# Adding a residual in other stages and copying a slot's weights aside, in an early-fusion model with routed experts

## The chip, the cores and the metric

The kernel runs on one core of a Trainium2 chip. The metric is the device time of one execution in microseconds (us), as the median of three runs: 3856.27 us before the change (3849.01 to 3858.05).

## The reference, cut to what matters

Sixteen images of 224 x 224 and sixteen texts of 77 tokens go through one layer. There are 807 tokens of 192 numbers for each sample: 1 class token, 729 patches and the text. The kernel works on 840 rows for each sample, 13,440 in all.

```python
h = concat([tokenise(x), txt], axis=1)       # 16 x 807 x 192
# block
x  = layernorm(h)
x2 = x + mixer(rmsnorm(x, norm1))            # conv, silu, a recurrence over time, gate
ff = gelu(rmsnorm(x2, norm2) @ ff_w1 + ff_b1) @ ff_w2 + ff_b2
h2 = h + (x2 + ff)                           # h2 of the kernel
# routed experts
x3 = layernorm(h2)
# softmax over 8 gates, the top 2 of them, a place in the expert's buffer for each
z  = rmsnorm(buf) * norm_e                   # rows gathered by expert
y  = buf + (silu(z @ w_gate) * (z @ w_up)) @ w_2     # 512 hidden
out = h2 + sum over the two experts of weight * y
```

What matters here: h2 is a sum of four parts, the down product of the feed-forward, x2, h and the vector ff_b2 (b2 in the kernel). x2 is known at the end of the mixer, h at the start of the block.

## The kernel before

**Stages.** The program runs six stages one after another: tokenizer (0 to 247 us of the profiled execution), normalise (247 to 466), step_kernels (466 to 786), mixer (786 to 1985), feed_forward (1985 to 2720, its last groups included) and experts (to the end). Each is a block with one program for each engine; the engines wait for each other by semaphores. Between stages, rows lie in DRAM: h_rows (h), x_rows and x_t (x and its transpose), x2_rows, slots (rows in the order of their experts).

**Order within a stage.** A stage's engine program is a list of (lag, function): in time slot s, each engine calls its functions in the order of the list, a function with lag l on group s - l. `turns` writes this for groups (normalise and feed_forward: 28 groups of 4 x 120 rows), `mixer_turns` for the 112 tiles of 120 rows, `expert_turns` for the 64 expert slots of 512 rows, eight for each expert. Most buffers are double, index p. A wait on done(n - 2) is a wait until the buffer's last use, two groups ago, is over. `settle` adds to a semaphore that nobody waits for; it costs no operation of the engine.

**normalise.** SP loads h (load, waiting until centred of two groups ago is over). VectorE takes the statistics (stats, L328 to L333). GpSimd makes the scale factors in scales (L364 to L369), six operations of 120 x 4 numbers that wait for one another. VectorE makes x from h (centred, L341, four operations of 120 x 192). Order on VectorE in a slot: centred of the group before, stats, params_kept.

**mixer.** Each tile takes five slots. SP loads x (load_x, to the tile xin). VectorE's order in a slot is written by hand in `slot`: two taps of conv (L934, L937), output of four tiles ago (L996: x2 = the out product + xin), sums (L948), kernel_by (L966: the scores, once TensorE has them, by the kernel of the recurrence), the third tap, unit (L955), the fourth tap, then skipped_in, gating and new_state. GpSimd's norms (a power, L814 and L817) run between sums and unit. ScalarE stores x2 (store, last in its order).

**feed_forward.** SP loads x2 and h (load, L1201 and L1202). GpSimd's scale makes the factor of the rmsnorm (L1226, L1227), and then, behind it in the same function, the residual:

```python
link(eng.tensor_tensor(hx[:, p, :, :], x2[:, p, :, :], h[:, p, :, :], ALU.add))            # L1231
eng.tensor_tensor(hx[:, p, :, :], hx[:, p, :, :], b2[...].to_broadcast(...), ALU.add)      # L1232
```

total on VectorE (L1347) adds hx to the down product. The layer norm, the gates, the choice of the two experts (second, base, places: L1409 to L1425) and the weights (L1445) are small operations of VectorE that follow; then GpSimd scatters the rows to slots (L1264). ScalarE makes gelu (L1306), for which the down matmuls of TensorE wait (L1486 is the wait ahead of them; L1496 are the matmuls).

**experts.** A row of slots has EX = 4 numbers ahead of its 192: where the answer goes, two weights, and the expert's number that chooses between them. For each slot u, SP loads four tiles of 128 such rows (load, L1637 and L1638). TensorE transposes them (turned, L1763), multiplies (up, L1774 to L1779, ten matmuls of 512 columns for each of four parts; down, L1790). VectorE casts the transposed tiles (kept, L1730 and the helper of L122), multiplies gate and up (product, L1740, behind silu of ScalarE, L1709) and makes the weight and the place of each row (weights, L1747 to L1751). weights reads the four numbers in the tile z itself:

```python
eng.wait_ge(e["freed"], done(u - 2))                                  # the scatter of u - 2 is over
eng.scalar_tensor_tensor(weight[:, p, :], z[:, p, :, 3], first[:, bass.ds(x, 1)], z[:, p, :, 2], ...)
eng.tensor_tensor(to[:, p, :], z[:, p, :, 0], trash[:, :], ALU.max)
eng.tensor_tensor(weight[:, p, :], weight[:, p, :], z[:, p, :, 1], ALU.add).then_inc(e["to"], 1)
```

load(u) writes the buffer that slot u - 2 used, so it waits for z_mm(u - 2), the transposes, and to(u - 2), the weights. In slot s, VectorE runs kept(s), product(s - 1), weights(s - 1); TensorE runs turned(s), up(s - 1), down(s - 2). ScalarE scales the answers by weight (answer, L1717). GpSimd adds them to the output by indirect DMA (scatter, L1689, three slots behind), and in three slots of each expert prepares the next one: scaled and the load of w2 (L1647), split, fetch.

Of the kernel before, what the change touches and what calls it, by code (L numbers as in the profile page):

```python
# [16 lines left out]
ALU = mybir.AluOpType  # L17
# [3 lines left out]
B = 16  # L21
# [42 lines left out]
def done(n):  # L64


    return n + 1 + AHEAD
# [57 lines left out]
class Space:  # L125
# [5 lines left out]

    def phase(self):
        return ExitStack()
# [17 lines left out]
def tokenizer(nc, sp, blocks, tok_w, tok_b, cls, pos, txt, h_rows, slots):  # L151


    with sp.phase() as ctx:
# [23 lines left out]
        s_const, s_zero, s_zout = sp.sem("tk_const"), sp.sem("tk_zero"), sp.sem("tk_zeroed")  # L178
# [5 lines left out]
        with nc.Block() as block:  # L184
# [53 lines left out]
            def _(eng):  # L238
                eng.wait_ge(s_const, 16 * 10)
# [15 lines left out]
            def _(eng):  # L255
                eng.wait_ge(s_const, 16 * 10)
# [22 lines left out]
def normalise(nc, sp, c, h_rows, w_in, norm1, x_rows, xt, params):  # L279

    with sp.phase() as ctx:
# [4 lines left out]
        h = sp.sb(ctx, "nm_h", [L, 2, GT4, D])  # L286
        st = sp.sb(ctx, "nm_st", [L, 2, GT4, 6])
# [8 lines left out]
        s_const, s_w = sp.sem("nm_const"), sp.sem("nm_w")  # L296
# [6 lines left out]
        s_link, s_glink = sp.sem("nm_link"), sp.sem("nm_glink")  # L303

        with nc.Block() as block:
            @block.sync
            def _(eng):
                start_counts(eng, *s_sx, *s_sxt, *s_sp, s_x, s_xr, s_tp, s_xt, s_pt, s_pp)
                eng.dma_start(ident[:, :], c["ident"]).then_inc(s_const, 16)
                eng.dma_start(wp[:, :, :], w_in[:, 2 * DI:2 * DI + 2 * H].rearrange("(k p) n -> p k n", p=K2)).then_inc(s_const, 16)  # L310
                eng.dma_start(n1[:, :], norm1).then_inc(s_const, 16)

                def load(g, p, i):
# [3 lines left out]
                turns(eng, NG, [(0, load)])  # L317

            @block.vector
            def _(eng):  # L320
                eng.wait_ge(s_const, 48)
# [31 lines left out]
            def _(eng):  # L353
# [17 lines left out]
                turns(eng, NG, [(0, scales)])  # L371
# [69 lines left out]
def step_kernels(nc, sp, c, params, kern_rows, steps):  # L441
# [5 lines left out]
    with sp.phase() as ctx:  # L447
# [27 lines left out]
        s_const, s_par, s_mem = sem("const"), sem("par"), sem("mem")  # L475
# [7 lines left out]
        with nc.Block() as block:  # L483
# [106 lines left out]
            def _(eng):  # L590
                eng.wait_ge(s_const, 16)
# [69 lines left out]
def mixer(nc, sp, c, x_rows, xt, kern_rows, steps, x2_rows):  # L661
# [8 lines left out]
    with sp.phase() as ctx:  # L670
# [3 lines left out]
        def sem(name):  # L674
# [19 lines left out]
        xin = sb("xin", [L, 2, D])  # L694
        vb = sb("vb", [128, 2, 3, 3 + L])
# [25 lines left out]
        s_const, s_w, s_mem = sem("const"), sem("w"), sem("mem")  # L721
# [3 lines left out]
        s_store = [sem("store0"), sem("store1")]  # L725
        s_conv_part = sem("conv_part")
        names = ("vmm", "gmm", "vtaken", "halo_in", "halo_out", "conv", "silu", "bcmm", "ut", "sq", "u", "gate",
                 "rs", "rn", "bcn", "br", "cr", "tb", "tr", "cm", "crt", "smm", "m", "ymm", "stmm", "st",
                 "ud", "gsum", "gy", "gyt_mm", "gyt", "omm", "x2", "rlink")
# [9 lines left out]
        with nc.Block() as block:  # L739
            @block.sync  # L740
            def _(eng):
                start_counts(eng, *s_store, s_kern, *e.values())
# [33 lines left out]
            def _(eng):  # L776
# [6 lines left out]
                eng.wait_ge(s_const, 16 * 10)  # L783
# [63 lines left out]
            def _(eng):  # L847

                eng.wait_ge(s_const, 16 * 10)
# [55 lines left out]
                def store(ci, b, p, i):  # L905
                    k = ci * B + b
                    eng.wait_ge(e["x2"], done(k))
                    eng.dma_start(tile(x2_rows, ci, b), x2[:, p, :]).then_inc(s_store[p], 16)

                mixer_turns(eng, in_order((2, squares), (2, inputs), (1, silu), (2, masked), (2, unit_c), (0, values),  # L910
                                          (3, gated), (0, gates), (4, store)))
                for p in range(2):
                    eng.wait_ge(s_store[p], AHEAD + 16 * (NT // 2))

            @block.vector
            def _(eng):
                eng.wait_ge(s_const, 16 * 10)
# [73 lines left out]
                def output(ci, b, p, i):  # L991
                    k = ci * B + b
                    eng.wait_ge(e["omm"], done(k))
                    eng.wait_ge(s_xin[p], 16 * i + 16)
                    eng.wait_ge(s_store[p], AHEAD + 16 * i)
                    eng.tensor_tensor(x2[:, p, :], b_st[0:L, 0:D], xin[:, p, :], ALU.add).then_inc(e["x2"], 1)  # L996

                def slot(tile):
# [6 lines left out]
                    other(2, sums)  # L1005
                    other(3, kernel_by)
# [10 lines left out]
            def _(eng):  # L1017
                eng.wait_ge(s_const, 16 * 10)
# [92 lines left out]
def feed_forward(nc, sp, c, x2_rows, h_rows, slots, out):  # L1111
# [4 lines left out]
    with sp.phase() as ctx:  # L1116
# [11 lines left out]
        b2 = sb("b2", [L, D])  # L1128
# [9 lines left out]
        h = sb("h", [L, 2, GT4, D])  # L1138
        hx = sb("hx", [L, 2, GT4, D])
# [35 lines left out]
        s_const, s_w, s_mem = sem("const"), sem("w"), sem("mem")  # L1175
# [6 lines left out]
        names = ("ss", "r", "xr", "xt_mm", "xt_head", "xt", "up", "gelu", "down", "hx", "h2", "stats", "q", "x3", "x3t_mm", "x3t",  # L1182
# [3 lines left out]
        with nc.Block() as block:  # L1186
            @block.sync
            def _(eng):
# [7 lines left out]
                eng.dma_start(b2[:, :], c["ff_b2"].rearrange("(o d) -> o d", o=1).to_broadcast([L, D])).then_inc(s_const, 16)  # L1196

                def load(g, p, i):
                    eng.wait_ge(e["xr"], done(g - 2))
                    eng.wait_ge(e["hx"], done(g - 2))  # L1200
                    eng.dma_start(x2[:, p, :, :], row_tiles(x2_rows, g)).then_inc(s_in[p], 16)  # L1201
                    eng.dma_start(h[:, p, :, :], row_tiles(h_rows, g)).then_inc(s_in[p], 16)  # L1202
# [10 lines left out]
            def _(eng):  # L1213
# [4 lines left out]
                eng.wait_ge(s_const, 16 * 12)  # L1218

                def scale(g, p, i):  # L1220

                    link = chain(eng, s_scale, 2 * g, settled=sp.settled)
# [50 lines left out]
            def _(eng):  # L1273
# [42 lines left out]
                eng.wait_ge(s_const, 16 * 12)  # L1316
# [3 lines left out]
            def _(eng):  # L1320
                eng.wait_ge(s_const, 16 * 12)
# [19 lines left out]
                def total(g, p, i):  # L1341
                    eng.wait_ge(e["hx"], done(g))
                    eng.wait_ge(e["base"], done(g - 4))
                    settle(eng, sp.settled)
                    for j in range(2):
                        eng.wait_ge(e["down"], done(2 * g + j))
                        ins = eng.tensor_tensor(of(h2, g)[:, 2 * j:2 * j + 2, :], bank[4 + j][0:L, 0:2 * D].rearrange("t (j d) -> t j d", j=2),  # L1347
                                                hx[:, p, 2 * j:2 * j + 2, :], ALU.add)
# [110 lines left out]
            def _(eng):  # L1459
                eng.wait_ge(s_const, 16 * 12)  # L1460
# [116 lines left out]
def experts(nc, sp, c, slots, out):  # L1577
# [7 lines left out]
    with sp.phase() as ctx:  # L1585
# [15 lines left out]
        trash = sb("trash", [128, NJ])  # L1601
        to = sb("to", [128, 2, NJ], I32)
# [11 lines left out]
        s_const = sem("const")  # L1614
# [5 lines left out]
        names = ("w", "z_mm", "zt", "gu", "silu", "h", "down", "ans", "to", "freed")  # L1620
# [5 lines left out]
        with nc.Block() as block:  # L1626
            @block.sync
            def _(eng):
# [96 lines left out]
            def _(eng):  # L1725
                def kept(u, p, i, x, px):
                    eng.wait_ge(e["z_mm"], done(u))
# [14 lines left out]
                def weights(u, p, i, x, px):  # L1742

                    eng.wait_ge(s_in[p], 32 * i + 32)
                    eng.wait_ge(e["freed"], done(u - 2))
                    settle(eng, sp.settled)
                    eng.scalar_tensor_tensor(weight[:, p, :], z[:, p, :, 3], first[:, bass.ds(x, 1)], z[:, p, :, 2],  # L1747
                                             ALU.is_equal, ALU.mult).then_inc(s_tlink, 1)
                    eng.tensor_tensor(to[:, p, :], z[:, p, :, 0], trash[:, :], ALU.max)
                    eng.wait_ge(s_tlink, u + 1)  # L1750
                    eng.tensor_tensor(weight[:, p, :], weight[:, p, :], z[:, p, :, 1], ALU.add).then_inc(e["to"], 1)  # L1751

                eng.wait_ge(s_const, 48)
# [3 lines left out]
            def _(eng):  # L1757
# [37 lines left out]
                eng.wait_ge(s_const, 48)  # L1795
# [4 lines left out]
def program(nc, a, out, upto=9, keep="Internal"):  # L1800
    with ExitStack() as outer:
# [6 lines left out]
        x2_rows = rows("x2_rows", N)  # L1808
# [6 lines left out]
        normalise(nc, sp, a, h_rows, a["w_in"], a["norm1"], x_rows, xt, params)  # L1815
# [3 lines left out]
        with ExitStack() as ctx:  # L1819
            steps = Steps(sp, ctx)  # L1820
            step_kernels(nc, sp, a, params, kern_rows, steps)
            mixer(nc, sp, a, x_rows, xt, kern_rows, steps, x2_rows)
        if upto < 4:
            return
        feed_forward(nc, sp, a, x2_rows, h_rows, slots, out)
# [73 lines left out]
```

## Time and profile before

| | before |
|---|---|
| median of three runs | 3856.27 us |
| profiled execution, its own time | 3861.86 us |
| its span, first to last instruction | 3860.1 us |
| mean granted TensorE clock (share of full speed) | 0.897 |
| TensorE matmul busy (PE) | 3230.6 us, 84% |
| TensorE weight load busy (PEld) | 2661.3 us, 69% |
| VectorE busy (DVE) | 2050.4 us, 53% |
| GpSimd busy (POOL) | 1843.4 us, 48% |
| ScalarE busy (ACT) | 1158.6 us, 30% |

Engines in the rows: PE is TensorE's matmul, PEld its weight load, DVE VectorE, ACT ScalarE, POOL GpSimd, SP the engine that issues most loads. L12 is line 12 of the kernel. In a row of a group or an instruction, "out<-in" are the names of the buffers (mx_ mixer, ff_ feed-forward, ex_ experts, nm_ normalise) followed by shapes; an idle time stands in square brackets or behind the bar, with what ended it behind "<-". Shares over the whole span mix stages with different limits.

### The profile page before, as it was taken

Reading aid. Unit: us, or ns where it says so; the run is one execution under the profiler, and the core shown is the slowest. Engines: PE = TensorE matmul, PEld = TensorE weight load, DVE = VectorE, ACT = ScalarE, POOL = GpSimd, SP = SyncE. Lnnn points to the kernel's source line nnn. Section 1 sums busy time; section 2 is a strip of 40 time slices with the busy share of each in tenths; the row PEclk is TensorE's granted clock in tenths of the full one; section 3 lists DMA queues with packets and bytes.
Section 4 is the critical chain, followed back from the end, with each engine's and each line's share of the span. In section 5 each row is a group of like instructions: output and inputs, shape, how many; then the busy total and the mean of one; then the engine's idle time right before and its main releaser. Section 6 shows DMA issues by size and latency. Waiting matters only on the chain. (4 is left out here: it accounts for less than half of the span.)

```text
span 3860.1 us, 65494 instructions
## 1 busy us (share of the span) xinstructions
PE 3230.6 (84%) x17514; PEld 2661.3 (69%) x17514; DVE 2050.4 (53%) x5837; ACT 1158.6 (30%) x3109; POOL 1843.4 (48%) x2331
## 2 busy tenths in 40 slices
PE   8966555469999999999969999994598899898997
PEld 8952144357777777777748888883487787787886
DVE  1124389947667676677734777775233333333332
ACT  0013332233443433433424444441122222222221
POOL 0014324445555555555534777776434544543533
PEclk9976665579999999999989999996799999999999
DMA  6545455432212122221121232222333333433333
GB/s 215 211 145 155 130 142 131 103 76 65 60 52 75 50 71 55 55 67 45 28 57 43 78 88 83 77 69 67 77 56 65 66 61 65 66 59 62 62 57 42
DMA packets 297616, 311.70 MB, mean 81 GB/s; under 512 B 81147, under 2 KB 264668, under 8 KB 296436
## 3 DMA queue, kind: packets, MB, share of 16 engines
q1 hardware_dynamic: 196355, 185.09, 18.8%
q0 software_dynamic: 51200, 57.00, 9.3%
q10 hardware_dynamic: 49937, 68.32, 5.1%
q8 instruction: 33, 0.54, 0.1%
q14 instruction: 91, 0.75, 0.1%
HBM read 149.19 MB, written 157.36 MB: 79 GB/s over the span
## 5 line engine op out<-in xcount | busy, mean ns | idle before, releaser
L1689 POOL DMA_INDIRECT out_rows<-ex_ans,ex_to x256 | 397.0, 1551 | 554.5 <-ACT ex_ans L1717 458.1
L1740 DVE TENSOR_TENSOR ex_ht<-ex_sil,ex_bank 128x512 f32<-128x512 f32 x256 | 176.0, 688 | 341.1 <-ACT ex_sil L1709 341.1
L1790 PE MATMUL ex_bank<-ex_w,ex_ht 128*128 128x192 f32 x2048 | 342.9, 326 | 0.0
L1709 ACT ACTIVATE ex_sil<-ex_bank 128x512 f32<-128x512 f32 x256 | 153.3, 599 | 629.5 <-PE ex_bank L1779 629.5
L1790 PEld LDWEIGHTS ex_bank<-ex_w,ex_ht 128*128 128x128 f32 x2048 | 336.0, 190 | 4.9
L1730 DVE CAST ex_zt_head<-ex_bank 128x512 fp32r<-128x512 f32 x128 | 82.4, 686 | 419.0 <-PE ex_bank L1763 419.0
L937 DVE SCALAR_TENSOR_TENSOR mx_cv<-mx_vb,mx_cw,mx_cv 128x120 f32<-128x120 f32 x1008 | 295.6, 346 | 0.0
L597 PE MATMUL kn_acc<-kn_ident,kn_ring 112*120 112x112 f32 x726 | 149.2, 376 | 166.8 <-DVE kn_ring L579 151.7
L1264 POOL DMA_INDIRECT slots<-ff_z,ff_sidx x224 | 227.6, 1016 | 116.5 <-issue 72.3
L817 POOL TENSOR_TENSOR mx_rn<-mx_rs,mx_half 120x12 f32<-120x12 f32 x112 | 257.8, 2302 | 21.1 <-POOL mx_rs L814 21.1
L597 PEld LDWEIGHTS kn_acc<-kn_ident,kn_ring 112*120 112x120 f32 x726 | 115.1, 202 | 201.3 <-DVE kn_ring L579 142.7
L1496 PE MATMUL ff_bank<-ff_w,ff_gt 128*120 128x192 f32 x1344 | 235.9, 338 | 0.0
L1496 PEld LDWEIGHTS ff_bank<-ff_w,ff_gt 128*120 128x120 f32 x1344 | 230.3, 192 | 0.0
L884 ACT ACTIVATE mx_vt<-mx_cv 128x360 f32<-128x360 f32 x112 | 56.4, 503 | 575.2 <-DVE mx_cv L937 575.2
L1774 PE MATMUL ex_bank<-ex_zt_rest,ex_w_low_head 128*128 128x512 f32 x512 | 209.8, 410 | 2.8 <-DVE ex_zt_rest L122 2.8
L966 DVE TENSOR_TENSOR mx_m<-mx_bank,st_kern 120x360 f32<-120x360 f32 x224 | 163.6, 770 | 87.3 <-PE mx_bank L1061 87.3
L509 POOL COPY kn_units<-kn_ring 112x12 f32<-112x12 f32 x120 | 117.7, 981 | 191.2 <-DVE kn_ring L579 191.2
L1763 PE MATMUL ex_bank<-ex_ident,ex_z 128*128 128x128 f32 x512 | 77.3, 299 | 154.0 <-DMA ex_z<-slots 151.2
L1037 PEld LDWEIGHTS mx_bank<-mx_xts,mx_wg 96*128 96x128 f32 x1344 | 170.9, 195 | 49.5 <-issue 24.2
L1775 PE MATMUL ex_bank<-ex_zt_head,ex_w_low_rest 128*128 128x512 f32 x512 | 203.6, 398 | 0.0
L1776 PE MATMUL ex_bank<-ex_zt_head,ex_w_low_head 128*128 128x512 f32 x512 | 203.2, 397 | 0.0
L1778 PE MATMUL ex_bank<-ex_zt_rest,ex_w_high 128*128 128x512 f32 x512 | 202.9, 396 | 0.0
(235 smaller groups left out, 7725.5 us busy)
## 6 DMA issues: line engine op xcount, KB each, us to landing
kern_rows<-st_kern SPq DMA_DIRECT2D x15, 2160.0 KB, 12.9
st_kern<-kern_rows SPq DMA_DIRECT2D x72, 450.0 KB, 4.0
slots<-tk_zeros ACTq DMA_DIRECT2D x8, 3136.0 KB, 11.3
ex_z<-slots SPq DMA_DIRECT2D x64, 392.0 KB, 3.6
nm_h<-h_rows SPq DMA_DIRECT2D x28, 360.0 KB, 4.2
x_rows<-nm_x ACTq DMA_DIRECT2D x28, 360.0 KB, 4.7
x_t<-nm_xts ACTq DMA_DIRECT2D x28, 360.0 KB, 5.1
mx_xts<-x_t SPq DMA_DIRECT2D x112, 90.0 KB, 2.4
```

Of the source, the lines that this page charges most:

```text
L597: ins = eng.transpose(acc[n % 2][0:L, 128 * h:128 * h + CB], src(h), ident[0:CB, 0:CB])
L817: eng.tensor_tensor(rn[:, p, :], rs[:, p, :], half[:, :], ALU.pow).then_inc(e["rn"], 1)
L937: ins = eng.scalar_tensor_tensor(cv[:, p, f, :], vb[:, p, f, tap:tap + L], cw[:, f, tap:tap + 1], cv[:, p, f, :], ALU.mult, ALU.add)
L1264: eng.indirect_dma_start(out=slots[:, :], out_offset=IndirectOffsetOnAxis(ap=sidx[:, p, k, j:j + 1], axis=0), in_=z[:, p, j, :], in_offset ...
L1496: ins = eng.matmul(o, gt[:, p, f, L * j:L * j + L], w2[:, f, :], start=(f == 0), stop=(f == NF - 1))
L1689: eng.indirect_dma_start(out=out[:, :], out_offset=IndirectOffsetOnAxis(ap=to[:, p, j:j + 1], axis=0), in_=ans[:, p, j, :], in_offset=None ...
L1740: eng.tensor_tensor(ht[:, p, f, :], sil[:, f % 2, :], bank[3 + 2 * (f % 2)][:, :], ALU.mult).then_inc(e["h"], 1)
L1774: eng.matmul(o, w_low[0][:, px, cols], zts[1][:, p, 0, :], start=True, stop=False)
L1775: eng.matmul(o, w_low[1][:, px, cols], zts[0][:, p, 0, :], start=False, stop=False)
L1776: eng.matmul(o, w_low[0][:, px, cols], zts[0][:, p, 0, :], start=False, stop=False)
L1778: eng.matmul(o, w_high[:, px, cols], zts[1][:, p, 1, :], start=False, stop=False)
L1790: ins = eng.matmul(o, ht[:, p, f, 128 * j:128 * j + 128], w2[:, px, f, :], start=(f == 0), stop=(f == NH - 1))
```

## The change

Two edits, and one of housekeeping.

The residual: normalise loads b2 once, and a new GpSimd function biased, behind scales, makes hb = h + b2, one add of 120 x 768 for each group. SP stores it to hb_rows (store_hb, two slots behind). load of normalise waits for biased too. In the mixer, SP loads a tile of hb behind that of x; a new VectorE function residual (between sums and kernel_by) makes hx = x2 + hb, and ScalarE stores it to hx_rows behind x2. In feed_forward, hx is loaded where h was, into four buffers, and both adds of GpSimd's scale go.

The experts: VectorE's kept first copies the four numbers of each row, 128 x 16 in all, to a tile extras; weights reads them there; load(u) waits for this copy of u - 2 instead of to(u - 2).

Housekeeping: the semaphores on which each stage counted the loads of its constants become one, with running counts (`sp.const`, `constants(n)`).

```diff
@@ normalise
                 def load(g, p, i):
                     eng.wait_ge(s_x, done(g - 2))
+                    eng.wait_ge(s_hb, done(g - 2))
                     eng.dma_start(h[:, p, :, :], row_tiles(h_rows, g)).then_inc(s_in[p], 16)
+                def store_hb(g, p, i):
+                    eng.wait_ge(s_hb, done(g))
+                    eng.dma_start(row_tiles(hb_rows, g), hb[:, p, :, :]).then_inc(s_shb[p], 16)
+                turns(eng, NG, [(0, load), (2, store_hb)])
...
+                def biased(g, p, i):
+                    eng.wait_ge(s_in[p], 16 * i + 16)
+                    eng.wait_ge(s_shb[p], AHEAD + 16 * i)
+                    settle(eng, sp.settled)
+                    eng.tensor_tensor(hb[:, p, :, :], h[:, p, :, :], b2[:, :].unsqueeze(1).to_broadcast([L, GT4, D]), ALU.add).then_inc(s_hb, 1)
+                turns(eng, NG, [(0, scales), (0, biased)])
@@ mixer
                     eng.dma_start(xin[:, p, :], tile(x_rows, ci, b)).then_inc(s_xin[p], 16)
+                    eng.wait_ge(e["hx"], done(k - 2))
+                    eng.dma_start(hb[:, p, :], tile(hb_rows, ci, b)).then_inc(s_hbin[p], 16)
...
                     eng.dma_start(tile(x2_rows, ci, b), x2[:, p, :]).then_inc(s_store[p], 16)
+                    eng.wait_ge(e["hx"], done(k))
+                    eng.dma_start(tile(hx_rows, ci, b), hx[:, p, :]).then_inc(s_shx[p], 16)
...
+                def residual(ci, b, p, i):
+                    k = ci * B + b
+                    eng.wait_ge(e["x2"], done(k))
+                    eng.wait_ge(s_hbin[p], 16 * i + 16)
+                    eng.wait_ge(s_shx[p], AHEAD + 16 * i)
+                    eng.tensor_tensor(hx[:, p, :], x2[:, p, :], hb[:, p, :], ALU.add).then_inc(e["hx"], 1)
...
                     other(2, sums)
+                    other(4, residual)
                     other(3, kernel_by)
@@ feed_forward
                     eng.dma_start(x2[:, p, :, :], row_tiles(x2_rows, g)).then_inc(s_in[p], 16)
-                    eng.dma_start(h[:, p, :, :], row_tiles(h_rows, g)).then_inc(s_in[p], 16)
+                    eng.wait_ge(e["h2"], done(g - 4))
+                    eng.dma_start(hx[:, bass.ds(g % 4, 1), :, :].rearrange("t o j d -> t (o j) d"), row_tiles(hx_rows, g)).then_inc(s_in[p], 16)
...
-                    eng.wait_ge(e["h2"], done(g - 2))
-                    eng.wait_ge(s_in[p], 32 * i + 32)
-                    settle(eng, sp.settled)
-                    link(eng.tensor_tensor(hx[:, p, :, :], x2[:, p, :, :], h[:, p, :, :], ALU.add))
-                    eng.tensor_tensor(hx[:, p, :, :], hx[:, p, :, :], b2[:, :].unsqueeze(1).to_broadcast([L, GT4, D]), ALU.add).then_inc(e["hx"], 1)
@@ experts
                 def load(u, p, i):
                     eng.wait_ge(e["z_mm"], done(u - 2))
-                    eng.wait_ge(e["to"], done(u - 2))
+                    eng.wait_ge(e["extras"], done(u - 2))
...
                 def kept(u, p, i, x, px):
+                    eng.wait_ge(s_in[p], 32 * i + 32)
+                    eng.wait_ge(e["to"], done(u - 2))
+                    eng.tensor_copy(extras[:, p, :, :], z[:, p, :, 0:EX]).then_inc(e["extras"], 1)
                     eng.wait_ge(e["z_mm"], done(u))
...
                 def weights(u, p, i, x, px):
-                    eng.wait_ge(s_in[p], 32 * i + 32)
+                    eng.wait_ge(e["extras"], done(u))
                     eng.wait_ge(e["freed"], done(u - 2))
...      # and z[:, p, :, n] in its three operations becomes extras[:, p, :, n]
```

## Rows read from the trace of the kernel before

**Rows 1.** Stages feed-forward and experts: window, us, engines' busy time (x instructions), PEclk, DMA share, GB/s.

```profile
1985.00:2672.00 687.00, 593.81 (x3356) 544.38 (x3356) 454.27 (x1963) 278.36 (x725) 459.21 (x541) 0.91 0.27 74
2737.00:3840.00 1103.00, 1004.07 (x5104) 879.62 (x5104) 365.71 (x697) 246.81 (x512) 495.31 (x325) 0.97 0.37 61
```

**Rows 2.** Waits of TensorE in the experts: idle us, times, longest.

```profile
PE ex_bank L1763 <- DMA ex_z<-slots: 97.4, 62, 8.0
```

**Rows 3.** Timeline of a plain expert slot: start, us, engine, line, [idle before, releaser].

```profile
2969.25 1.09 PE L1763 MATMUL ex_bank<-ex_ident,ex_z 128*128 128x128 f32 x8 [0.96 <-DMA ex_z<-slots]
...
2980.97 0.17 DVE L1751 TENSOR_TENSOR ex_weight<-ex_weight,ex_z 128x4 f32<-128x4 f32 x1
...
2985.61 1.09 PE L1763 MATMUL ex_bank<-ex_ident,ex_z 128*128 128x128 f32 x8 [0.97 <-DMA ex_z<-slots]
...
2986.86 1.29 DVE L1730 CAST ex_zt_head<-ex_bank 128x512 fp32r<-128x512 f32 x2 [5.72 <-PE ex_bank L1763]
```

**Rows 4.** Chain of waits, 3064 to 3084 us: start, us, link.

```profile
3065.63 8.15 DMA ex_z<-slots
...
3075.92 0.43 PE ex_bank L1774
...
3080.09 0.23 PE ex_bank L1774
```

**Rows 5.** Timeline at the same switch of experts.

```profile
3064.84 0.61 POOL L1647 DMA_DIRECT2D ex_w<-in_w  x1 [2.78 <-DMA out_rows<-ex_ans,ex_to]
...
3073.95 1.96 PE L1763 MATMUL ex_bank<-ex_ident,ex_z 128*128 128x128 f32 x8 [6.42 <-DMA ex_z<-slots]
```

**Rows 6.** Line 1747 by itself: ns of the shortest, median, longest.

```profile
L1747 DVE SCALAR_TENSOR_TENSOR ex_weight<-ex_z,ex_first x64: 217/218/1962, 2750.1 to 3830.2; 128x4 f32<-128x4 f32 x64
```

**Rows 7.** Timeline of the feed-forward, GpSimd and VectorE.

```profile
2117.15 1.01 POOL L1227 TENSOR_TENSOR ff_r<-ff_ss,ff_half 120x4 f32<-120x4 f32 x1 [0.19 <-POOL ff_ss L1226]
...
2118.13 1.83 POOL L1231 TENSOR_TENSOR ff_hx<-ff_x,ff_h 120x768 f32<-120x768 f32 x1
...
2120.14 1.83 POOL L1232 TENSOR_TENSOR ff_hx<-ff_hx,ff_b 120x768 f32<-120x768 f32 x1 [0.18 <-POOL ff_hx L1231]
...
2120.22 1.79 DVE L1425 COPY ff_z<-ff_small 120x4 f32<-120x4 f32 x1
```

**Rows 8.** Timeline of normalise, GpSimd and VectorE.

```profile
344.20 1.04 POOL L369 TENSOR_TENSOR nm_sc<-nm_sc,nm_half 120x4 f32<-120x4 f32 x1 [0.18 <-POOL nm_sc L368]
...
345.45 1.25 DVE L341 TENSOR_SCALAR nm_x<-nm_h,nm_mv,nm_sc 120x192 f32<-120x192 f32 x4 [3.85 <-POOL nm_sc L369]
...
348.63 0.23 POOL L364 TENSOR_SCALAR nm_sc<-nm_mv 120x4 f32<-120x4 f32 x1 [3.38 <-DVE nm_mv L333]
```

**Rows 9.** Timeline of the mixer, VectorE and GpSimd.

```profile
1414.93 0.36 DVE L996 TENSOR_TENSOR mx_x<-mx_bank,mx_xin 120x192 f32<-120x192 f32 x1 [0.52 <-PE mx_bank L1053]
...
1416.12 2.30 POOL L817 TENSOR_TENSOR mx_rn<-mx_rs,mx_half 120x12 f32<-120x12 f32 x1 [0.19 <-POOL mx_rs L814]
...
1416.20 1.46 DVE L966 TENSOR_TENSOR mx_m<-mx_bank,st_kern 120x360 f32<-120x360 f32 x2 [0.73 <-PE mx_bank L1061]
1417.58 0.84 DVE L937 SCALAR_TENSOR_TENSOR mx_cv<-mx_vb,mx_cw,mx_cv 128x120 f32<-128x120 f32 x3
```

**Rows 10.** Waits of VectorE in the mixer: idle us, times, longest.

```profile
DVE mx_m L966 <- PE mx_bank L1061: 87.3, 112, 1.0
```

**Rows 11.** Waits of TensorE and GpSimd in the feed-forward, in the same form.

```profile
PE ff_bank L1486 <- ACT ff_gt L1306: 42.7, 25, 3.2
...
POOL slots L1264 <- DVE ff_z L1445: 41.1, 22, 2.7
```

**Rows 12.** Lines of VectorE in the feed-forward: busy us, mean ns | idle before.

```profile
L1420 DVE TENSOR_TENSOR ff_work<-ff_mask,ff_base 120x32 f32<-120x32 f32 x50 | 26.6, 532 | 1.7
L1418 DVE TENSOR_TENSOR ff_work<-ff_mask,ff_place 120x32 f32<-120x32 f32 x50 | 26.4, 529 | 0.9
```

**Rows 13.** Line 1420 by itself, as in group 6.

```profile
L1420 DVE TENSOR_TENSOR ff_work<-ff_mask,ff_base x56: 191/191/1765, 2099.2 to 2682.7; 120x32 f32<-120x32 f32 x56
```

More of the change, by code:

```diff
@@ L311, in _ @@
                 eng.dma_start(n1[:, :], norm1).then_inc(s_const, 16)
+                eng.dma_start(b2[:, :], c["ff_b2"].rearrange("(o d) -> o d", o=1).to_broadcast([L, D])).then_inc(s_const, 16)
                 def load(g, p, i):
                     eng.wait_ge(s_x, done(g - 2))
+                    eng.wait_ge(s_hb, done(g - 2))
                     eng.dma_start(h[:, p, :, :], row_tiles(h_rows, g)).then_inc(s_in[p], 16)
-                turns(eng, NG, [(0, load)])
+                def store_hb(g, p, i):
+                    eng.wait_ge(s_hb, done(g))
+                    eng.dma_start(row_tiles(hb_rows, g), hb[:, p, :, :]).then_inc(s_shb[p], 16)
+                turns(eng, NG, [(0, load), (2, store_hb)])
+                for p in range(2):
+                    eng.wait_ge(s_shb[p], AHEAD + 16 * (NG // 2))
             @block.vector
             def _(eng):
-                eng.wait_ge(s_const, 48)
+                eng.wait_ge(s_const, loaded)
                 for k in range(2):
@@ L369, in scales @@
                     eng.tensor_tensor(r, tm2, half[0:L, :], ALU.pow).then_inc(s_sc, 1)
-                turns(eng, NG, [(0, scales)])
+                def biased(g, p, i):
[3 more added lines that the diff above has]
+                    eng.tensor_tensor(hb[:, p, :, :], h[:, p, :, :], b2[:, :].unsqueeze(1).to_broadcast([L, GT4, D]), ALU.add).then_inc(s_hb, 1)
+                eng.wait_ge(s_const, loaded)
+                turns(eng, NG, [(0, scales), (0, biased)])
             @block.scalar
@@ L590, in _ @@
             def _(eng):
-                eng.wait_ge(s_const, 16)
+                eng.wait_ge(s_const, loaded)
                 def heads_turned(n, src):
@@ L658, in in_order, with mixer @@
     return slot
-def mixer(nc, sp, c, x_rows, xt, kern_rows, steps, x2_rows):
+def mixer(nc, sp, c, x_rows, hb_rows, xt, kern_rows, steps, x2_rows, hx_rows):
     with sp.phase() as ctx:
@@ L1017, in _ @@
             def _(eng):
-                eng.wait_ge(s_const, 16 * 10)
+                eng.wait_ge(s_const, loaded)
                 eng.wait_ge(s_w, 2)
@@ L1108, in _, with feed_forward @@
                                           (3, gated)))
-def feed_forward(nc, sp, c, x2_rows, h_rows, slots, out):
+def feed_forward(nc, sp, c, x2_rows, hx_rows, slots, out):
     NF = FF // 128
@@ L1217, in _ @@
                 eng.wait_ge(s_mem, 3)
-                eng.wait_ge(s_const, 16 * 12)
+                eng.wait_ge(s_const, loaded)
                 def scale(g, p, i):
-                    link = chain(eng, s_scale, 2 * g, settled=sp.settled)
+                    link = chain(eng, s_scale, g, settled=sp.settled)
                     eng.wait_ge(e["ss"], done(g))
@@ L1320, in _ @@
             def _(eng):
-                eng.wait_ge(s_const, 16 * 12)
+                eng.wait_ge(s_const, loaded)
                 for k in range(2):
@@ L1601, in experts @@
         trash = sb("trash", [128, NJ])
+        extras = sb("extras", [128, 2, NJ, EX])
         to = sb("to", [128, 2, NJ], I32)
@@ L1619, in experts @@
         s_wlink, s_zlink, s_tlink = sem("w_link"), sem("z_link"), sem("to_link")
-        names = ("w", "z_mm", "zt", "gu", "silu", "h", "down", "ans", "to", "freed")
+        names = ("w", "z_mm", "zt", "gu", "silu", "h", "down", "ans", "to", "freed", "extras")
         e = {n: sem(n) for n in names}
@@ L1821, in program @@
             step_kernels(nc, sp, a, params, kern_rows, steps)
-            mixer(nc, sp, a, x_rows, xt, kern_rows, steps, x2_rows)
+            mixer(nc, sp, a, x_rows, hb_rows, xt, kern_rows, steps, x2_rows, hx_rows)
         if upto < 4:
             return
-        feed_forward(nc, sp, a, x2_rows, h_rows, slots, out)
+        feed_forward(nc, sp, a, x2_rows, hx_rows, slots, out)
         if upto < 5:
```

73 lines of the change are left out of this document (41 added, 32 removed).

## Prediction

> **What bounds the kernel now.** I read first the table of stages: the stages follow one another, so each has a limit of its own. In the experts TensorE is busy 1004 of 1103 us, in the feed-forward 594 of 687 us at a granted clock of 0.91 [rows 1]. Then the waits inside the experts: of TensorE's idle time there, 97.4 us in 62 waits stand before the transposes of line 1763, and all end with the load of ex_z [rows 2]. The timeline of a plain slot shows how: weights ends on VectorE at 2981.14, only then can SP issue the load, and when it lands TensorE has been idle for 0.97 us; its transposes start at 2985.61 [rows 3]. From one set of transposes to the next it is 16.36 us (2969.25 to 2985.61), of which 15.4 is TensorE's work.
>
> The chain of waits shows a dearer slot, one at which GpSimd changes experts. The load issued at 3065.63 takes 8.15 us, and after it TensorE's matmuls step at 0.43 us before they are back at 0.23 [rows 4]. GpSimd has begun to issue the next expert's weight loads at 3064.84, and TensorE waits 6.42 us; its eight transposes then take 1.96 us, where a plain slot has 1.09 [rows 3, 5].
>
> **Experts, the change.** load(u) now waits for the copy extras(u-2) and the transposes of u-2, no longer for weights(u-2). extras(u-2) stands on VectorE ahead of the casts of slot u-2, and weights(u-2) came behind product in slot u-1. So the load can go out well over a slot before it is needed, some 24 us against a transfer of 3 to 8. SP's queue holds nothing else. The 97.4 us go. The half-clock starts go with the idle time ahead of them: 7 of the 62 sets of transposes were of the long kind (the one at 3073.95 stands for them), and each loses (1.96 - 1.09) + 10 x (0.43 - 0.23) = 2.9 us with the ten matmuls behind it; one is milder, so 2.8 x 7 = 19.6. Bounds: nothing, and 20.
>
> What is added is one copy of 128x16 numbers a slot; I price it like the small operations of weights, 0.2 us [rows 3, 6]. VectorE waits 5.72 us a slot for the transposes [rows 3], and the copy lies in that wait, free, unless GpSimd holds it up. At three slots per expert GpSimd scales, splits or fetches weights between two scatters, frees the answer buffers late, and so weights, which waits for them, comes late and under a GpSimd operation: it takes up to 1.96 us instead of 0.22 [rows 6]. The copy now follows it at once. If copy and casts come a whole 1.8 us late, TensorE's third pair of matmuls waits for product by up to 1 us (the rest is slack of the casts); two such slots in each of six experts make 12 us. The lower bound is 0; I take 6, half-way. Experts: -97.4 - 19.6 + 6 = -111.
>
> **Normalise.** GpSimd gets one add of 120x768 for each of 28 groups. The feed-forward has the same shape today: 1.83 us [rows 7]. GpSimd and VectorE take turns in this stage: the last operation of scales ends at 345.24, VectorE's centred starts at 345.45, and GpSimd then waits 3.38 us for the next statistics [rows 8]. By time alone the add fits into that gap. But it is next on GpSimd, its input loaded long ago, and in the feed-forward such an add starts at 2118.13, when the operation before it ends (2117.15 + 1.01) [rows 7]. So it starts ahead of centred. And VectorE's copy of 120x4 numbers, begun at 2120.22 under GpSimd's add of 2120.14, takes 1.79 us and ends with it [rows 7]. I take centred to be held the same way, until 345.24 + 1.83 = 347.07 instead of 345.45: 1.62 us in 28 groups, +45. The lower bound is 0, if a tensor_scalar isn't held, which no row shows under a long add; the upper 28 x 1.83 = 51. The value is near the top because the copy is the nearest row. The Trainium skill (SBUF — State Buffer, Who interferes with whom) says that copy and tensor_scalar alike can enter a mode with both ports and then block, or are blocked by, a GpSimd instruction for its whole length; by it the term is this 45, and if the rule didn't reach tensor_scalar it would be 0. Besides: store_hb stands on SP behind load(g), whose new wait (biased of g-2) falls due some 1.6 us after the old one, while loads run ahead by a group; both at nothing, and one constant more at the start below 1 us.
>
> **Mixer.** One add of 120x192 on VectorE per tile, between sums and kernel_by. Output, of the same size, takes 0.36 us [rows 9]. After sums VectorE waits 0.73 us before kernel_by for the scores matmul [rows 9], 87.3 us over the 112 tiles [rows 10]. The add lies in that wait, at no cost; without the cover it is 112 x 0.36 = 40 us. What can leak is GpSimd's side: its norms start as soon as sums is done, and the add may keep them from SBUF for a moment. I take 0.05 us a tile, +6; bounds 0 and 40. The load of hb stands on SP behind load_x and goes out two tiles ahead; the store of hx stands on ScalarE behind that of x2, and its wait is over by then (ScalarE has passed silu, which waits for a later part of the same VectorE slot). Both at nothing.
>
> **Feed-forward.** GpSimd loses two adds of 1.83 us per group [rows 7]. GpSimd isn't the limit: it waits 41.1 us for VectorE's weights before it scatters [rows 11]. What the adds cost is VectorE's time: lines 1420 and 1418 take 532 and 529 ns in the mean and 191 alone, (0.341 + 0.338) x 50 = 34 us [rows 12, 13]. They lie on the way from the down matmuls through places, weights, scatter and z rows to gelu, for which TensorE waits 42.7 us [rows 11]. This way spans two groups (the scatter of one slot, gelu and matmuls of the next, the down of the one after), so a microsecond saved on it is worth half: -17. Bounds: 0, if something else is late next, and -43, all of TensorE's wait. The h load becomes the hx load, of the same size; its wait, h2(g-4), is long past.
>
> **Sum.** The profiled execution took 3861.86 us, its span 3860.1 and 1.8 around it: 3861.9 - 111 + 45 + 6 - 17 = 3785. It lay 5.6 us above the median of the timed runs, 3856.27, so for a median I forecast 3780, 2.0% less. A change under 0.3% (11.6 us) can't be told from none.
>
> **Rivals.**
> *Centred isn't held in normalise.* For: no row has it held. Against: the copy was. 3780 - 45 = 3735.
> *GpSimd takes the place of the load at the switches.* For: scale, split and fetch come in three slots running, and weights and the copy queue behind them. Against: the casts have until the next slot's up. If the waits of six switches (34 us together, rows 5 have one) and their slow starts (17) stay instead of my 6: +45, 3825.
> *The mixer's add isn't covered.* For: the scores matmul may come later by as much. Against: TensorE's own order releases it, not VectorE. 3780 + 34 = 3814.
> *The mixer's add is caught behind GpSimd's power operation*, line 817, 2.30 us from 1416.12 [rows 9]: this ends slower. If it is issued behind that one, it and kernel_by wait until 1418.42 instead of 1416.20: 2.2 us x 112 = 246, 4020; the sign turns when that strikes in a third of the tiles (76 us of 246). Against it: three taps of line 937 at 1417.58, with two operands in SBUF like the add, run inside that operation in 0.84 us [rows 9]. By the Trainium skill's same section a two-input VectorE instruction that starts behind a GpSimd instruction reading SBUF is blocked until its end; the row differs, and I go by the row.
> *The load stays tied to weights*, by an order on VectorE that I misread: nothing gained in the experts, 3780 + 111 = 3891, slower.
>
> **Chances and numbers.** Forecast 0.58 (its own range 3760 to 3800), centred free 0.15, GpSimd at the switches 0.12, add uncovered 0.08, add caught 0.04, load still tied 0.03. For 8 in 10 the range reaches down over most of the centred-free case and up over the switch case: 3728 to 3835. Faster by over 0.3% are the first four, less a quarter of the third for its spread: 0.90; within 0.03; slower 0.07.
>
> **What would show it.** Experts: the wait before line 1763 near zero, slots of 15.4 us, no matmul steps of 0.43. Normalise: groups longer by 1.6 us, and the first of four operations of line 341 at some 2 us. Mixer: the wait before kernel_by shorter by some 0.3 us, the stage longer by under 10. Feed-forward: lines 1418 and 1420 at 0.19 us, the stage some 17 us shorter. I am wrong if waits before line 1763 stay at the switches, if the gelu wait doesn't move, or if the mixer's tiles grow.

## The result and the profile after

The changed kernel takes 3736.07 us in the median (3730.01 to 3742.12, four runs), 0.9691 of the kernel before on the same chip, with a 95% interval of 0.967 to 0.9712: 3.1% faster, where 2.0% was forecast. Its profiled execution took 3737.88 us, its span 3736.2.

The time lies in stages, and each begins with the load of its identity matrix on SP. In the timeline of the changed kernel:

```profile
249.92 0.35 SPq L319 DMA_DIRECT2D nm_ident<-in_ident  x1
...
516.90 0.43 SPq L515 DMA_DIRECT2D kn_ident<-in_ident  x1
...
839.56 0.37 SPq L774 DMA_DIRECT2D mx_ident<-in_ident  x1
...
2030.77 0.36 SPq L1235 DMA_DIRECT2D ff_ident<-in_ident  x1
...
2718.49 0.37 SPq L1668 DMA_DIRECT2D ex_ident<-in_ident  x1
```

With the same loads of the kernel before (at 246.99, 473.57, 795.73, 1981.49 and 2714.48 us) the difference comes apart:

| stage, us | before | after | change | forecast |
|---|---|---|---|---|
| tokenizer | 247.0 | 249.9 | +2.9 | 0 |
| normalise | 226.6 | 267.0 | +40.4 | +45 |
| step_kernels | 322.2 | 322.7 | +0.5 | 0 |
| mixer | 1185.8 | 1191.2 | +5.4 | +6 |
| feed-forward | 733.0 | 687.7 | -45.3 | -17 |
| experts | 1145.6 | 1017.7 | -127.9 | -111 |
| together | 3860.1 | 3736.2 | -123.9 | -77 |

The total, 3736, is what the first rival gave (centred isn't held, 3735). The table says no to it: normalise is 40 us longer. Two terms that were too small, together by 45 us, stand where the rival's 45 would have been. The total lies outside the forecast's own range (3760 to 3800) and inside the wide one (3728 to 3835) only because that had been drawn down for this rival: that it fits is luck. Whoever looks at the total alone takes the wrong mechanism for shown.

**Normalise.** Timeline of the changed kernel, GpSimd and VectorE, then line 359 by itself (ns, shortest, median, longest), and the kernel before one group after the line of [rows 8]:

```profile
339.17 1.04 POOL L387 TENSOR_TENSOR nm_sc<-nm_sc,nm_half 120x4 f32<-120x4 f32 x1 [0.18 <-POOL nm_sc L386]
340.18 1.80 POOL L393 TENSOR_TENSOR nm_hb<-nm_h,nm_b 120x768 f32<-120x768 f32 x1
340.45 2.52 DVE L359 TENSOR_SCALAR nm_x<-nm_h,nm_mv,nm_sc 120x192 f32<-120x192 f32 x4 [3.82 <-POOL nm_sc L387]
...
349.02 2.56 DVE L359 TENSOR_SCALAR nm_x<-nm_h,nm_mv,nm_sc 120x192 f32<-120x192 f32 x4 [3.86 <-POOL nm_sc L387]
```

```profile
L359 DVE TENSOR_SCALAR nm_x<-nm_h,nm_mv,nm_sc x112: 365/369/1853, 263.3 to 497.0; 120x192 f32<-120x192 f32 x112
```

```profile
352.70 1.25 DVE L341 TENSOR_SCALAR nm_x<-nm_h,nm_mv,nm_sc 120x192 f32<-120x192 f32 x4 [3.81 <-POOL nm_sc L369]
```

The add starts when scales ends and centred starts inside it. The four operations take 2.52 us instead of 1.25 [rows 8], the first of them up to 1.85; the next group comes after 8.57 us instead of 7.25.

**Mixer.** Timeline, and VectorE's wait ahead of kernel_by (us, times, longest):

```profile
1420.14 0.35 DVE L1039 TENSOR_TENSOR mx_hx<-mx_x,mx_hb 120x192 f32<-120x192 f32 x1
...
1420.86 1.47 DVE L1000 TENSOR_TENSOR mx_m<-mx_bank,st_kern 120x360 f32<-120x360 f32 x2 [0.38 <-PE mx_bank L1105]
1420.87 2.30 POOL L848 TENSOR_TENSOR mx_rn<-mx_rs,mx_half 120x12 f32<-120x12 f32 x1 [0.19 <-POOL mx_rs L845]
```

```profile
DVE mx_m L1000 <- PE mx_bank L1105: 51.6, 107, 1.5
```

The add takes 0.35 us, and the wait behind it shrinks by that much, from 87.3 to 51.6 us [rows 10].

**Feed-forward.** The two mask lines in the lines' view, and the waits of TensorE and GpSimd:

```profile
L1457 DVE TENSOR_TENSOR ff_work<-ff_mask,ff_base 120x32 f32<-120x32 f32 x50 | 9.7, 193 | 1.7
L1455 DVE TENSOR_TENSOR ff_work<-ff_mask,ff_place 120x32 f32<-120x32 f32 x50 | 9.4, 188 | 0.9
```

```profile
PE ff_bank L1523 <- ACT ff_gt L1343: 19.8, 25, 2.2
...
POOL slots L1301 <- DVE ff_z L1482: 60.3, 23, 3.0
```

From 532 and 529 ns to 193 and 188 [rows 12], and TensorE waits 19.8 us for gelu, not 42.7 [rows 11].

**Experts and the clock.** Stretches of the changed kernel (columns as in [rows 1]), the waits of TensorE in the experts, all of them, and two successive sets of transposes:

```profile
2034.00:2676.00 642.00, 573.89 (x3356) 527.76 (x3356) 411.74 (x1961) 278.11 (x725) 358.50 (x484) 0.94 0.28 78
...
2740.00:3716.00 976.00, 973.35 (x5104) 868.10 (x5104) 392.46 (x760) 246.80 (x512) 495.70 (x324) 1.00 0.40 68
```

```profile
PE ex_bank L1815 <- issue: 2.1, 1, 2.1
PE ex_bank L1815 <- DVE ex_ht L1781: 1.1, 1, 1.1
```

```profile
2966.24 1.04 PE L1804 MATMUL ex_bank<-ex_ident,ex_z 128*128 128x128 f32 x8
...
2981.41 1.04 PE L1804 MATMUL ex_bank<-ex_ident,ex_z 128*128 128x128 f32 x8
```

The wait for the load is gone, at the switches too. A slot takes 15.17 us, and TensorE is busy for 973 of 976 us at a granted clock of 1.00, that is at its level of 2.4 GHz throughout; before it was 0.97 of it in the mean, with 1004 us busy for the same 5104 matmuls [rows 1].

### The profile page after: what moved, and what is told of

It is laid out like the page before. It is cut to its first block and busy times, and to the rows that moved or that the text cites. A ratio compares the mean times of both kernels' runs of the same rounds, so it can differ in the third digit from the quotient of the medians.

```text
span 3736.2 us, 66425 instructions
## 1 busy us (share of the span) xinstructions
PE 3183.4 (85%) x17514; PEld 2637.4 (71%) x17514; DVE 2101.5 (56%) x6013; ACT 1156.9 (31%) x3109; POOL 1791.9 (48%) x2303
## 5 line engine op out<-in xcount | busy, mean ns | idle before, releaser
L278 PE MATMUL tk_acc<-tk_w_main,tk_main 128*111 128x192 f32 (+1 forms) x896 | 185.3, 330 | 19.4 <-DMA tk_posrow<-in_pos 16.3
L1820 PE MATMUL ex_bank<-ex_zt_head,ex_w_high 128*128 128x512 f32 x512 | 199.9, 390 | 0.0
L1000 DVE TENSOR_TENSOR mx_m<-mx_bank,st_kern 120x360 f32<-120x360 f32 x224 | 163.5, 769 | 51.9 <-PE mx_bank L1105 51.6
```

The lines of the kernel that those rows point to most:

```text
L1820: ins = eng.matmul(o, w_high[:, px, cols], zts[0][:, p, 1, :], start=False, stop=True)
```

## The experiments

Where a run is called the changed kernel with an edit, the stages of its profile that the edit doesn't touch tell how far a stage moves by itself: normalise 265.0 to 267.0, mixer (one add) 1188.2 to 1196.3, feed-forward 684.7 to 697.9, experts 1016.9 to 1019.0 us. The mixer of run 3 falls out of this, at 1207.4 us.

### 1. The two halves alone

Edits: the experts' hunk of the diff on the kernel before; all the rest of the diff without it.

> The kernel before, with the edit of the experts alone. Theory A, the stages add up: the experts stage goes from 1145.6 to about 1017.7 us as in the changed kernel, the kernel to 3857 - 128 = 3729. Theory B, part of the 128 us came from what the residual's edit left behind for the experts (row positions, transfers): less than 115 us, 3742 or more.

> The changed kernel with the experts as before: the residual's edit alone. Theory A, from the stages of the two profiles: tokenizer +2.9, normalise +40.4, step_kernels +0.5, mixer +5.5, feed-forward -45.3, together +4.0: 3861, no measurable difference from 3857. Theory B, the terms of the prediction: +45 + 6 - 17 = +34, 3891.

Measured: the experts alone 0.9665 (0.9648 to 0.9682), stage 1018.5 us. The residual alone 1.0004 (0.9992 to 1.0015), 3862.79 us beside 3864.08; normalise 265.1, mixer 1188.2, feed-forward 691.5. Theory A both times: the stages add up. The whole gain is the experts' copy; the residual's half takes from normalise what it gives the feed-forward.

### 2. Is the overlap what costs in normalise?

```diff
 def biased(g, p, i):
     eng.wait_ge(s_in[p], 16 * i + 16)
     eng.wait_ge(s_shb[p], AHEAD + 16 * i)
+    eng.wait_ge(s_x, done(g))          # centred of this group is over
```

> The changed kernel, with one wait more: GpSimd's add of h and b2 in normalise starts only when centred of the same group is over. Theory A, centred is held by the add: in the changed kernel the first of centred's four operations takes up to 1.85 us and a group 8.57 us, so without the overlap the stage goes from 267 us back to 227 to 231, and the kernel from 3736 to about 3698. Theory B, the stage is longer for what else was added (the store of hb on SP, the load that waits for the add, the constant): the wait only delays the add, the stage stays at 260 us or more and the kernel at 3735 or above. Theory C, the statistics of the next group, which the add now lies beside, are held in centred's place: about 1.8 us in 28 groups, 50 us more than theory A, 3745.

Measured: 0.9577 (0.9555 to 0.9598), 3696.99 us, normalise 231.6. The timeline of this run:

```profile
345.14 1.80 POOL L394 TENSOR_TENSOR nm_hb<-nm_h,nm_b 120x768 f32<-120x768 f32 x1 [1.67 <-DVE nm_x L359]
...
347.01 0.22 POOL L382 TENSOR_SCALAR nm_sc<-nm_mv 120x4 f32<-120x4 f32 x1
...
351.05 1.25 DVE L359 TENSOR_SCALAR nm_x<-nm_h,nm_mv,nm_sc 120x192 f32<-120x192 f32 x4 [3.88 <-POOL nm_sc L387]
```

And the statistics by themselves (ns, as above):

```profile
L346 DVE BATCH_NORM_STATS2 nm_st<-nm_h x112: 341/345/361, 256.1 to 455.8; 120x6 f32<-120x192 f32 x112
```

The same add of 1.80 us now lies beside the statistics, which keep their 0.34 us (none of the 112 takes over 0.361), and centred takes 1.25 us: theory A. One wait gives back 35 of the 40 us. In five rounds beside the changed kernel:

> The changed kernel itself, for comparison on one chip with the run below: 0.969 of the kernel before, 3730 to 3745.

> The changed kernel with the one wait more in normalise, in five rounds beside the changed kernel: the stage of 267.0 us was 231.6 with it, so 0.9 to 1.1% below the changed kernel, 0.957 to 0.961 of the kernel before.

3743.90 us (0.9685, 0.9666 to 0.9704) and 3706.19 us (0.9585, 0.9567 to 0.9602): this version beats both kernels, the changed one by 1.0%.

### 3. The add on VectorE

`biased` moves to VectorE's list, behind stats: `turns(eng, NG, [(1, centred), (0, stats), (0, biased), (3, params_kept)])`.

> The changed kernel, with the add of h and b2 in normalise made by VectorE behind the statistics, in its wait of 3.8 us for GpSimd's scales. Theory A (an overlap with a GpSimd add is the cost, and VectorE has the time): stage 227 to 235 us, kernel 3698 to 3705. Theory B, the hold works both ways and GpSimd's first small operation of scales waits for VectorE's add of some 0.85 to 1.5 us: stage 250 to 265, kernel 3720 to 3735.

Measured: 0.9619 (0.96 to 0.9637), 3717.88 us; normalise 236.7, just above theory A's range, but the mixer, whose code is the same, took 1207.4, so the kernel lies between the two theories. Timelines of normalise and mixer:

```profile
348.30 0.96 DVE L372 TENSOR_TENSOR nm_hb<-nm_h,nm_b 120x768 f32<-120x768 f32 x1
348.71 0.64 POOL L388 TENSOR_SCALAR nm_sc<-nm_mv 120x4 f32<-120x4 f32 x1 [3.50 <-DVE nm_mv L351]
```

```profile
1143.02 0.66 DVE L967 TENSOR_SCALAR mx_cv<-mx_vb,mx_cw 128x120 f32<-128x120 f32 x3 [2.64 <-issue]
...
1145.67 0.85 DVE L970 SCALAR_TENSOR_TENSOR mx_cv<-mx_vb,mx_cw,mx_cv 128x120 f32<-128x120 f32 x3 [1.99 <-issue]
```

The hold works in both directions: under VectorE's add GpSimd's first small operation takes 0.64 us instead of 0.23, which is theory B's mechanism at a smaller price. The mixer lost most of its time where VectorE waits for nothing that the profile shows. These gaps come every 16 tiles, four times in the stage, at the turns of the outer loop of `mixer_turns`: the two tiles behind one took 23.7 to 25.4 us together, against 20.7 in the kernel before and 21.0 to 21.6 in the other kernels with one add, some 12 us in all. Another 6 us lie ahead of the first tile's output (48 us instead of 42), as they do in a few of the other runs. Why those gaps are longer in this program is open.

### 4. The load's wait put back

```diff
 def load(u, p, i):
     eng.wait_ge(e["z_mm"], done(u - 2))
     eng.wait_ge(e["extras"], done(u - 2))
+    eng.wait_ge(e["to"], done(u - 2))
```

> The changed kernel, in which the load of the experts waits for the weights of two slots ago again, as well as for the copy. Theory A, the wait alone is the cost: TensorE waits about 97 us before its transposes again, the stage goes from 1017.7 back to 1140 to 1150 us, the granted clock of the steady stretch from 1.00 to 0.97, the kernel to about 3736 + 128 = 3864. Theory B, something else of the edit helped, as weights that no longer read the tile z: the stage stays below 1100.

Measured: 1.0005 (0.9994 to 1.0016), 3862.32 us, stage 1144.7. The waits of TensorE in it:

```profile
PE ex_bank L1805 <- DMA ex_z<-slots: 98.5, 62, 7.3
```

Theory A: this one wait is all 128 us. TensorE's busy time in 1103 us is 1002.6 again, at 0.98.

### 5. What GpSimd's adds cost the feed-forward

Two operations come back behind scale, on a tile that nobody reads; for the powers the tile is 120x9 and the operation `pow`; in the third run the first add has the waits of the kernel before.

```diff
     eng.tensor_tensor(r[:, p, :], ss[:, p, :], half[:, :], ALU.pow).then_inc(e["r"], 1)
+    link(eng.tensor_tensor(idle[:, 1, :], idle[:, 0, :], idle[:, 2, :], ALU.add))
+    eng.tensor_tensor(idle[:, 1, :], idle[:, 0, :], idle[:, 2, :], ALU.add).then_inc(s_scale, 1)
```

> The changed kernel, in which GpSimd makes two adds of 120x768 numbers again behind scale of the feed-forward, on a tile that nobody reads. Theory A, those adds held VectorE's small operations, and this alone is the feed-forward's 45 us: lines that were the masks' products take about 530 ns in the mean again, the stage goes from 688 to 728 to 738 us, the kernel to about 3781. Theory B, the gain came from total no longer waiting for the sum, or from hx in four buffers: the stage stays at 688 to 700.

> The changed kernel, in which GpSimd spends the same 3.7 us a group in the same place on two powers of 120x9 numbers, which leave most of SBUF alone (by the slope between the powers of 120x4, 1.04 us, and 120x12, 2.30 us, 1.8 us each). Theory A, what cost was VectorE being held and not GpSimd's time: VectorE's small operations keep their 0.19 us, the stage stays at 688 to 695, the kernel at 3736 to 3743. Theory B, GpSimd's time was the cost: 728 to 738, kernel 3781.

> As the run with GpSimd's two adds back in the feed-forward, and these adds wait, as in the kernel before, for total of two groups ago and for the loads. The adds alone brought the stage from 688 to 719 us, of the 733 of the kernel before. Theory A, the 14 us that are missing are this wait in GpSimd's queue (31.8 us in the kernel before): stage 728 to 738, kernel 3780. Theory B, they are the load into two buffers, or total's own wait for the sum, which this kernel doesn't have: the stage stays at 713 to 725.

| run | feed-forward, us | wait for gelu, us | ratio of the whole kernel |
|---|---|---|---|
| changed kernel, nine profiles | 684.7 to 697.9, median 690.2 | 15.6 to 19.8, median 18.3 | 0.9691, 0.9685 |
| two powers | 703.5 | 27.8 | 0.9711 (0.9694 to 0.9728) |
| two adds | 719.1 | 36.4 | 0.9762 (0.9741 to 0.9784) |
| two adds that wait | 721.0 | 40.0 | 0.9755 (0.9735 to 0.9775) |
| kernel before; with the experts' half | 733.0; 729.4 | 42.7; 37.4 | 1; 0.9665 |

A mask line with two adds, and a timeline with the powers:

```profile
L1459 DVE TENSOR_TENSOR ff_work<-ff_mask,ff_place 120x32 f32<-120x32 f32 x50 | 28.0, 559 | 0.9
```

```profile
2168.85 1.78 POOL L1272 TENSOR_TENSOR ff_idle<-ff_idle 120x9 f32<-120x9 f32 x1
...
2170.21 0.19 DVE L1459 TENSOR_TENSOR ff_work<-ff_mask,ff_place 120x32 f32<-120x32 f32 x1
```

And of the run with the powers, the only wait of GpSimd's scatter for VectorE that is left between the first groups and the last:

```profile
POOL slots L1305 <- DVE ff_z L1486: 3.0, 1, 3.0
```

Neither theory alone. The adds cost 29 us by the stage (719.1 - 690.2) and as much by the ratio ((0.9762 - 0.9688) x 3861). The powers, as long, leave VectorE at 0.19 us and cost 13 us by the stage, 9 by the ratio, hardly clear of the spread; but the wait for gelu, 27.8 us, lies well clear of the nine profiles, some 10 us above their median. The trace shows why: the scatter waited 60.3 us for VectorE in the changed kernel and waits 3.0 here, so GpSimd is now the late one. With the adds the wait for gelu is 18 us above the median. What the adds cost beyond the powers, 16 to 20 us by the stage and the ratio and 9 by the wait for gelu, is put down to VectorE being held; that is a difference between two runs, and no run has the hold alone. The wait for total is worth nothing (721.0 against 719.1). The last 8 to 14 us to the kernel before are about as wide as the stage's own spread; the load into two buffers and total's wait for the sum were not tried by themselves.

### 6. The mixer's add

Edits: residual behind kernel_by in `slot`, so that it falls into GpSimd's power; and the add made three times.

> The changed kernel, with residual in the mixer behind kernel_by instead of ahead of it, so that VectorE comes to it in the middle of GpSimd's power of line 848 (2.30 us), which the add met nowhere before. Theory A, a two-input add of VectorE runs inside that power: it takes 0.35 us, uncovered now at most 0.36 us in 112 tiles, the stage goes from 1191 to at most 1232. Theory B, it is held until the power ends: about 0.8 us more for each, so the add takes some 1.2 us, and the stage grows by 110 to 135 us, the kernel to about 3860.

> The changed kernel with residual's add made three times in the mixer (the other two to a tile that nobody reads), 0.70 us more for a tile at the same place. Theory A, the one add is free because it lies in VectorE's wait for the scores, of which 51.6 us in 107 tiles are left, 0.48 us each: the rest, 0.22 us in 112 tiles, comes out, stage 1205 to 1220, against 1188 to 1196 in the kernels with one add. Theory B, VectorE has slack elsewhere in the tile as well: the stage stays at 1188 to 1200. Theory C, the add costs all it takes: 78 us more, 1270.

Behind kernel_by: 0.9672 (0.9655 to 0.9688), stage 1189.6, with this timeline:

```profile
1417.23 2.30 POOL L848 TENSOR_TENSOR mx_rn<-mx_rs,mx_half 120x12 f32<-120x12 f32 x1 [0.19 <-POOL mx_rs L845]
1418.61 0.34 DVE L1039 TENSOR_TENSOR mx_hx<-mx_x,mx_hb 120x192 f32<-120x192 f32 x1
```

The add starts and ends inside the power in 0.34 us, and the longest of all 112 takes 0.358: nothing is held, which is theory A. Three adds: 0.9707 (0.9688 to 0.9725), stage 1203.3, some 14 us above the usual 1189. Of the wait before kernel_by this is left in it:

```profile
DVE mx_m L1001 <- PE mx_bank L1108: 0.9, 1, 0.9
```

One add is free because it lies in that wait, and most of two more still do. But theory A's sum doesn't hold: the stage's 14 us are not 0.22 us a tile. Ten successive tiles between two turns of the loop, first in the changed kernel, then with three adds (columns as in [rows 1]):

```profile
1357.87:1460.88 103.01, 99.14 (x592) 75.28 (x591) 75.17 (x210) 41.14 (x140) 55.97 (x100) 1.00 0.32 85
...
1359.17:1462.62 103.45, 99.55 (x592) 75.21 (x591) 80.34 (x230) 41.19 (x140) 57.46 (x100) 1.00 0.32 85
```

VectorE works 0.52 us more in such a tile, less than 0.70, because adds in a row overlap in the profile; the wait gives 0.48 of it, and the tile grows by 0.04, some 5 us over the stage. Some 9 of the 14 us lie at the four gaps of run 3: the two tiles behind each take 22.1 to 25.0 us, where one add has 21.0 to 21.6.

## Why the prediction was right, and where its sum was not

**Normalise (+45): right in place, 5 us too much.** Centred is held by the add. The hold costs 1.32 us a group (8.57 - 7.25), not 1.62, which makes 37 of the 40 us, and run 2 shows that it is the overlap: without it 35 of 40 us come back. The other 3 lie in what I had put at nothing or nearly so (the new wait of the load, the store, the constant); they weren't taken apart. The Trainium skill (SBUF — State Buffer, Who interferes with whom) says that a tensor_scalar can be blocked by a GpSimd instruction for the whole length of it. The trace agrees: under the add, line 359 takes up to 1.85 us instead of 0.37.

**Mixer (+6): right by number, not by reason.** I allowed 0.05 us a tile for GpSimd's norms being delayed. In an ordinary tile the add costs nothing: fourteen tiles between two turns of the loop take 144.2 us in the kernel before and in the changed one. What it does cost is about half a microsecond at each of the four gaps, some 2 us, which the prediction doesn't have. The stage without the add was 1185.8 and 1193.5 us, with it 1188.2 to 1196.3 but for run 3, so 5.4 us are within its spread. The rival of an uncovered add (40 us) falls with it, and so does the rival with the power (run 6). There the Trainium skill's same section would have a two-input operation of VectorE blocked until the power ends; the measurement, 0.34 us inside the power, differs, and decides.

**Feed-forward (-17): mis-sized by 24 to 28 us; the steps that failed are "What the adds cost is VectorE's time" and a TensorE whose busy time stays as it was.** The measured saving is 41 to 45 us (690 or 687.7 against 731 or 733.0), the far bound. I had read a wait of GpSimd for VectorE [rows 11] as proof that GpSimd's time is free. It isn't: 3.6 us a group more on its queue made TensorE's wait for gelu some 10 us longer with VectorE undisturbed (run 5). And above all I had counted TensorE's waits, not its clock. The waits for gelu fell by 22.9 us, which is near the 17 that I forecast for them; TensorE's busy time fell by another 19.9 (593.8 to 573.9, the same 3356 matmuls), the granted clock rising from 0.91 to 0.94 [rows 1]. But not all of that is the change's doing. In the nine profiles with this feed-forward the busy time is 573.0 to 588.5 us, and the profile with the shortest wait for gelu of all, 15.6 us (run 6, the add behind kernel_by), has the longest, at the clock of the kernel before:

```profile
2030.00:2682.00 652.00, 588.49 (x3356) 542.76 (x3356) 412.36 (x1962) 277.81 (x725) 358.61 (x485) 0.91 0.28 77
```

Its stage takes 697.4 us, 36 less than before, with next to nothing from the clock. So the busy time is at least 5 us lower in each of the nine, and up to 15 us more come and go with the clock, for a reason that stays open; that is most of the stage's own spread.

**Experts (-111): right, mis-sized by 17.** The waits came to 94 us less (97.4 to 3.2), as forecast. TensorE's busy time fell by 30.7 us (1004.1 to 973.4), where I had 19.6 for seven slow starts only: a mean clock of 0.97 over 1103 us is some 33 us of full clock missing, and at 1.00 none is. Here the clock does go with the waits: run 4 brings back both (98.5 us of waits, 1002.6 us busy). The term of +6 for a copy held up at the switches was wrong, though the hold is there. Changed kernel, timeline at a switch:

```profile
2889.80 2.37 POOL L122 TENSOR_TENSOR ex_w_low_rest<-ex_w,ex_w_low_head 128x1024 fp32r<-128x1024 f32 x1 [0.18 <-POOL ex_w_low_head L1706]
2889.87 2.33 DVE L1767 COPY ex_extras<-ex_z 128x16 f32<-128x16 f32 x1
2892.11 1.27 DVE L1771 CAST ex_zt_head<-ex_bank 128x512 fp32r<-128x512 f32 x2
```

A copy of 0.17 us takes 2.33 under GpSimd's split, longer than the 1.8 I assumed. But the casts had that much time to spare: TensorE waits 3.2 us in the whole stage. The rival of GpSimd at the switches falls with it, and so does that of the load still tied to weights (run 4 makes it so, and loses all 128 us).

**The sum.** The five forecasts were off by -5 (normalise), -1 (mixer), -28 (feed-forward), -17 (experts) and +3 (tokenizer and step_kernels, whose code is unchanged): -47 us together before rounding, from 3785 to 3738.

## What to carry to other kernels

Ask of a saved wait of TensorE what it does to the clock as well: in the experts 31 us of busy time came on top of 94 us of waits, so look at busy time and granted clock of the stretch, not at idle time alone. And look at more than one profile: in the feed-forward the same question had answers from 5 to 21 us. Before moving work to an engine with idle time, ask what runs on its neighbour at that moment; a single wait that placed the same add 1.7 us later was worth 1.0% of the kernel. And judge by stages: a total that fits a mechanism can be two other errors.

## What the runs showed of the hardware

GpSimd's wide adds (120x768, 1.80 us; 128x1024, 2.37 us) hold some of VectorE's operations to their end: a tensor_scalar of 0.37 us became 1.85, a copy of 0.17 became 2.33, a tensor_tensor of 0.19 with two small inputs (120x32) became up to 1.77. They don't hold all that read SBUF: the statistics kept their 0.34 us beside the same add (run 2). GpSimd's powers, as long (120x9, 1.78 us; 120x12, 2.30 us), held nothing here: VectorE ran two-input operations of 0.19 and 0.34 us inside them. So it isn't the length of a GpSimd operation that counts; what makes the difference, perhaps how much it reads in that time, was not tried. And VectorE showed gaps of up to 3.0 us with no releaser at the four turns of the mixer's outer loop, sixteen tiles apart, only in kernels with the residual's add in it; each costs the two tiles behind it 0.3 to 0.9 us in most of them, 3 to 5 in run 3 and 1 to 4 with three adds.
